# Accumulating scatters into the output in place of a combining stage, in a graph attention and mixture-of-experts kernel

## The edit

The gates are computed during the routing and travel with each routed row, as the second gate and the difference of the two. In the tiles VectorE picks the gate and multiplies the result by it, and GpSimd adds the scaled rows into the output itself, by a scatter that accumulates. Each of these waits until the one before it has landed, since a token can be in two tiles. The attention's result `xs` is stored to the output during the routing, as what the scatters add to. The table of results, its load and the combining are gone.

```diff
-    RWD = DIM + 2
-    R_TOK, R_FIRST = DIM, DIM + 1
+    RWD = DIM + 4
+    R_TOK, R_FIRST, R_W1, R_DW = range(DIM, DIM + 4)
...
@@ SyncE, during the routing
+            for c in range(NCH):
+                sp.wait_ge(S["residual"], 2 * c + 2)
+                first = c * CB
+                blocks = CB if c + 1 < NCH else CB - 1
+                sp.dma_start(out[first * P:(first + blocks) * P, :].rearrange("(b p) d -> p b d", p=P),
+                             xs[:, first:first + blocks, :]).then_inc(S["out_begun"], 16)
+            sp.dma_start(out[(NB - 1) * P:N, :], xs[0:TAIL, NB - 1, :]).then_inc(S["out_begun"], 16)
...
@@ SyncE, after the tiles
-            for k in range(TR):
-                sp.wait_ge(S[f"stored{k}"], 16 * (NT // TR))
-            for c in range(NCH):
-                ge(sp, S["combined"], TOP * CB * (c - 1))
-                sp.dma_start(yg[c % 2][:, :, :], results_of[:, c * CB:(c + 1) * CB, :]).then_inc(S[f"yg_ready{c % 2}"], 16)
-            for c in range(NCH):
-                sp.wait_ge(S["combined"], TOP * CB * (c + 1))
...
+            sp.wait_ge(S["stored"], 16 * NT)
@@ GpSimd, the tiles
+            pool.wait_ge(S["out_begun"], 16 * (NCH + 1))
             for t in range(NT):
                 pool.wait_ge(S["y_copied"], t + 1)
-                nc.gpsimd.indirect_dma_start(results_dram, bass.IndirectOffsetOnAxis(dest[:, t:t + 1], 0),
-                                             yt[t % TR][:, :], None).then_inc(S[f"stored{t % TR}"], 16)
+                ge(pool, S["stored"], 16 * t)
+                nc.gpsimd.indirect_dma_start(out, bass.IndirectOffsetOnAxis(dest[:, t:t + 1], 0), yt[t % TR][:, :], None,
+                                             bounds_check=N - 1, oob_is_err=False, compute_op=ALU.add).then_inc(S["stored"], 16)
@@ VectorE, slots of a chunk
+                dve.wait_ge(S["gate_exp"], 2 * c + 2)
+                did(V.tensor_scalar(g_sum[:, :], g_exp[:, :], 1.0, None, ALU.add))
+                settle()
+                did(V.reciprocal(g_first[:, :], g_sum[:, :]))
+                settle()
+                did(V.tensor_tensor(g_second[:, :], g_first[:, :], g_exp[:, :], ALU.mult))
+                settle()
+                did(V.tensor_copy(hn[:, bass.ds(c * CB, CB), R_W1:R_W1 + 1], g_second[:, :].unsqueeze(2)))
+                did(V.tensor_tensor(hn[:, bass.ds(c * CB, CB), R_DW:R_DW + 1], g_first[:, :].unsqueeze(2), g_second[:, :].unsqueeze(2), ALU.subtract))
                 settle()
                 V.tensor_copy(slot[:, bass.ds(c * CC, CC)], slotf[:, :]).then_inc(S["slot_ready"], 1)
@@ VectorE, a tile
+                V.scalar_tensor_tensor(more[k][:, :], xt[k][:, R_FIRST:R_FIRST + 1], texp[:, bass.ds(t, 1)],
+                                       xt[k][:, R_DW:R_DW + 1], ALU.is_equal, ALU.mult).then_inc(S["more_ready"], 1)
+                ge(dve, S["y_copied"], t - TR + 1)
+                V.tensor_copy(dest[:, bass.ds(t, 1)], xt[k][:, R_TOK:R_TOK + 1])
+                dve.wait_ge(S["more_ready"], t + 1)
+                V.tensor_tensor(gate[k][:, :], more[k][:, :], xt[k][:, R_W1:R_W1 + 1], ALU.add).then_inc(S["dest_ready"], 1)
...
-                ge(dve, S[f"stored{k}"], 16 * i)
-                V.tensor_tensor(yt[k][:, :], bank[5 + k][:, 0:DIM], b2s[:, bass.ds(ex * DIM, DIM)], ALU.add).then_inc(S["y_copied"], 1)
+                V.tensor_tensor(ysum[k][:, :], bank[5 + k][:, 0:DIM], b2s[:, bass.ds(ex * DIM, DIM)], ALU.add).then_inc(S["y_summed"], 1)
+                dve.wait_ge(S["y_summed"], t + 1)
+                ge(dve, S["stored"], 16 * (t - TR + 1))
+                V.tensor_scalar(yt[k][:, :], ysum[k][:, :], gate[k][:, 0:1], None, ALU.mult).then_inc(S["y_copied"], 1)
...
@@ ScalarE, the routing
+            def gates(c):
+                act.wait_ge(S["router"], c * ROUTER + 2 * CB + 4)
+                ge(act, S["slots"], c * SLOTS)
+                A.activation(g_exp[:, :], behind[:, :], ACT.Exp).then_inc(S["gate_exp"], 1)
+
+                A.activation(warm[:, :], ones[:, 0:1], ACT.Sqrt).then_inc(S["gate_exp"], 1)
+
             roots(0)
             normed_turned(0)
-            with act.Fori(1, NCH) as c:
+            for c in range(1, NCH):
                 roots(c)
                 normed_turned(c)
-            act.wait_ge(S["route_act"], 1)
-            A.activation(e1[:, :], e1[:, :], ACT.Exp).then_inc(S["route_act"], 1)
+                gates(c - 1)
+            gates(NCH - 1)
```

More of the change, by code:

```diff
@@ L104, in gnn_ffn @@
     TR = 3
-    RWD = DIM + 2
-    R_TOK, R_FIRST = DIM, DIM + 1
+    RWD = DIM + 4
+    R_TOK, R_FIRST, R_W1, R_DW = range(DIM, DIM + 4)
     REGION = NB * P + P
     NULL = NX * REGION
-    DUMP = TOP * NB * P
     CC = CB * TOP
@@ L116, in gnn_ffn @@
     routed_dram = nc.dram_tensor("routed_rows", (NULL + P, RWD), F32, kind="Internal").ap()
-    results_dram = nc.dram_tensor("expert_results", (DUMP + TOP * NT, DIM), F32, kind="Internal").ap()
-    results_of = results_dram[0:DUMP, :].rearrange("(b p n) d -> p b (n d)", p=P, n=TOP)
     rec_groups = rec_dram[LEAD:LEAD + NSLOT, :].rearrange("(g p j) r -> g p (j r)", p=P, j=G)
@@ L245, in gnn_ffn @@
         hn = sb("hn", [P, NB, RWD])
-        w0 = sb("w0", [P, NB])
-        w1 = sb("w1", [P, NB])
         slot = sb("slot", [P, NC], I32)
@@ L252, in gnn_ffn @@
         fill_i = sb("fill_i", [1, NX], I32)
-        dest_sum = [sb(f"dest_sum{n}", [P, 1]) for n in range(TR)]
-        spare = sb("spare", [P, NT])
+        more = [sb(f"more{n}", [P, 1]) for n in range(TR)]
+        gate = [sb(f"gate{n}", [P, 1]) for n in range(TR)]
         dest = sb("dest", [P, NT], I32)
@@ L269, in gnn_ffn @@
         topi = sb("topi", [P, CB, 8], U32)
-        tops = sb("tops", [P, NB, TOP])
+        behind = sb("behind", [P, CB])
+        g_exp = sb("g_exp", [P, CB])
+        g_sum = sb("g_sum", [P, CB])
+        g_first = sb("g_first", [P, CB])
+        g_second = sb("g_second", [P, CB])
+        warm = sb("warm", [P, 1])
         topf = sb("topf", [P, CC])
-        e1 = sb("e1", [P, NB])
         hit = sb("hit", [P, NX, CC])
@@ L298, in gnn_ffn @@
         hidT = [sb(f"hidT{n}", [P, HID]) for n in range(TR)]
+        ysum = [sb(f"ysum{n}", [P, DIM]) for n in range(TR)]
         yt = [sb(f"yt{n}", [P, DIM]) for n in range(TR)]
-        yg = [acc[:, n * CC * DIM:(n + 1) * CC * DIM].rearrange("p (q d) -> p q d", q=CB) for n in range(2)]
         ffn.close()
@@ L312, in gnn_ffn @@
             acc_done init_ready ex_w ex_small rowc token_no residual den prep prep_act norm_ready hnT_done
-            xnT_ready logit_done router hit_ready counted slots slot_ready route route_act filled zrows_ready sent0
-            xt_ready0 xt_ready1 xt_ready2 tx_done xt_copied dest_summed dest_ready h_done h_summed gelu_done th_done hT_copied
-            y_done y_copied stored0 stored1 stored2 yg_ready0 yg_ready1 combined out_done""".split()
+            xnT_ready logit_done router hit_ready counted slots slot_ready route gate_exp filled zrows_ready sent0
+            xt_ready0 xt_ready1 xt_ready2 tx_done xt_copied more_ready gate_ready dest_ready h_done h_summed gelu_done th_done hT_copied
+            y_done y_copied stored out_begun y_summed out_done""".split()
         S = {n: sem(n) for n in names}
-        SLOTS, ROUTE = 7, 18
+        SLOTS, ROUTE = 12, 18
         PREP, HALF = 6 * CB + 3, 2 * CB + 1
@@ L570, in _ @@
             nc.gpsimd.memset(inner1[:, :, 0:1], 0.0).then_inc(S["rowc"], 1)
-            nc.gpsimd.iota(spare[:, :], [[TOP, NT]], base=DUMP, channel_multiplier=0,
-                           allow_small_or_imprecise_dtypes=True).then_inc(S["token_no"], 1)
-            nc.gpsimd.iota(hn[:, :, R_TOK:R_TOK + 1], [[TOP * P, NB], [0, 1]], base=0, channel_multiplier=TOP,
+            nc.gpsimd.iota(hn[:, :, R_TOK:R_TOK + 1], [[P, NB], [0, 1]], base=0, channel_multiplier=1,
                            allow_small_or_imprecise_dtypes=True).then_inc(S["token_no"], 1)
@@ L586, in _ @@
                 pool.wait_ge(S["residual"], 2 * c + 2)
-            pool.wait_ge(S["token_no"], 2)
+            pool.wait_ge(S["token_no"], 1)
             for c in range(NCH):
@@ L988, in router @@
                 settle()
-                did(V.tensor_copy(tops[:, bass.ds(c * CB, CB), :], top[:, :, 0:TOP]))
+                did(V.tensor_tensor(behind[:, :], top[:, :, 1], top[:, :, 0], ALU.subtract))
                 did(V.tensor_copy(topf[:, :].rearrange("p (q n) -> p q n", n=TOP), topi[:, :, 0:TOP]))
@@ L1063, in _ @@
             assert at[0] == ROUTE, at[0]
[L1064 to L1070, removed]
             dve.wait_ge(S["ex_w"], 16 * (KD + MH + 2))
@@ L1099, in copy_results @@
                 dve.wait_ge(S["dest_ready"], t + 1)
-                ge(dve, S[f"stored{k}"], 16 * i)
-                V.tensor_tensor(yt[k][:, :], bank[5 + k][:, 0:DIM], b2s[:, bass.ds(ex * DIM, DIM)], ALU.add).then_inc(S["y_copied"], 1)
-            dve.wait_ge(S["token_no"], 2)
```

(6 more changed lines are left out.)

## The program it belongs to

```python
logits = xn @ Wr + br                       # xn: (3125, 256), 8 experts
top_vals, top_idx = top_k(logits, 2)
w = softmax(top_vals)                       # two gates for each token
y = 0
for e in range(8):
    h = gelu(xn @ W1[e] + b1[e])            # 256 -> 512
    y = y + (h @ W2[e] + b2[e]) * w_full[:, e]   # 512 -> 256; w_full is 0 for experts not chosen
out = x + y                                 # x: the output of the attention layer
```

## Where the time went without the edit

| what | value |
|---|---|
| median of 3 runs | 1963.36 us (1961.98 to 1964.62) |
| the profiled execution's own time | 1961.78 us |
| span of its profile | 1960.0 us |
| busy share of the span: TensorE, VectorE, GpSimd, ScalarE | 75%, 66%, 56%, 34% |
| granted TensorE clock, 1680 to 1900 us | 1.00 |

### Profiler output for the unedited kernel

How to read it: one execution, slowest core, us unless ns; L and a number is a source line. 1 busy time by engine, 2 the same in 40 slices (tenths; PEclk the granted TensorE clock), 3 DMA queues, 4 the chain that set the end, 5 groups by cost and what they waited for, 6 DMA issues and landing times.

```text
span 1960.0 us, 41151 instructions
## 1 busy us (share of the span) xinstructions
PE 1470.5 (75%) x9029; PEld 1120.1 (57%) x9030; DVE 1301.4 (66%) x4361; ACT 666.0 (34%) x2265; POOL 1102.9 (56%) x1111
## 2 busy tenths in 40 slices
PE   5877877777873788888888888888875343999991
PEld 4756656656662666666666666666654242656560
DVE  6566666656665788888888888888776773444444
ACT  4333232322322444444444444444332111222220
POOL 1077777777777666666666666676552554121210
PEclk9976666666665999999999999999998556999996
DMA  9911111111112666666666666666995322111116
GB/s 263 349 34 33 37 32 33 38 32 33 38 32 73 175 175 172 172 172 173 173 172 170 171 175 173 166 179 166 150 149 89 137 77 98 57 57 56 58 49 207
DMA packets 142323, 235.10 MB, mean 120 GB/s; under 512 B 53045, under 2 KB 99770, under 8 KB 141914
## 3 DMA queue, kind: packets, MB, share of 16 engines
q0 software_dynamic: 53776, 155.75, 30.8%
q1 hardware_dynamic: 88522, 79.06, 13.9%
HBM read 180.79 MB, written 53.92 MB: 120 GB/s over the span
## 4 chain that ended last, share of the span: by engine, by line
PE 32%; issue 20%; DVE 19%; POOL 12%; DMA 8%; ACT 5%; DVEq 3%; ACTq 0%; POOLq 0%; SPq 0%
POOL sorted_edges L539 11%; PE bank L1594 6%; PE bank L1610 5%; PE bank L1480 5%; PE bank L1477 5%; DVE cc L835 4%; PE bank L1474 4%; DMA kv<-kv_table,rec 3%; ACT ke L1251 3%; DMA sorted_edges<-recb,pos 3%; PE bank L1352 3%; DVEq L882 2%; DVE prod L829 2%; DVE same L739 2%; PE bank L1487 2%
## 5 line engine op out<-in xcount | busy, mean ns | idle before, releaser
L557 POOL DMA_INDIRECT kv<-kv_table,rec x564 | 564.6, 1001 | 301.1 <-issue 249.1
L539 POOL DMA_INDIRECT sorted_edges<-recb,pos x392 | 400.9, 1023 | 211.7 <-issue 116.0
L1510 PE MATMUL bank<-wv,ohw 128*128 128x272 f32 x1128 | 298.9, 408 | 1.5 <-DVE wv L876 1.5
L1510 PEld LDWEIGHTS bank<-wv,ohw 128*128 128x128 f32 x1128 | 204.2, 191 | 39.1 <-DVE wv L876 1.6
L1251 ACT ACTIVATE ke<-bank 128x256 f32<-128x256 f32 x282 | 92.9, 381 | 375.1 <-PE bank L1480 375.1
L1474 PE MATMUL bank<-Wrpe,eaT 116*128 116x256 bf16 x564 | 111.0, 279 | 116.7 <-issue 85.0
L600 POOL DMA_INDIRECT expert_results<-yt,dest x57 | 54.4, 955 | 224.2 <-DVE yt L1101 224.2
L876 DVE TENSOR_TENSOR wv<-kv,wv 128x1024 f32<-128x1024 f32 x141 | 172.9, 1226 | 0.0
L1477 PE MATMUL bank<-q_tab,ohT 128*128 x846 | 142.1, 276 | 0.0
L1480 PE MATMUL bank<-kv,identb 128*128 128x256 bf16 x846 | 141.4, 277 | 0.0
L1416 PEld LDWEIGHTS bank<-cnt,loBT 128*128 128x128 f32 x784 | 130.4, 260 | 9.2 <-issue 9.1
(11 more groups left out here) (243 smaller groups left out, 3174.3 us busy)
## 6 DMA issues: line engine op xcount, KB each, us to landing
sorted_edges<-padrec SPq DMA_DIRECT2D x47, 366.0 KB
rec<-sorted_edges SPq DMA_DIRECT2D x141, 122.0 KB
kv<-kv_table,rec POOLq DMA_INDIRECT x564
xt<-routed_rows SPq DMA_DIRECT2D x57, 129.0 KB, 2.1
acc<-expert_results SPq DMA_DIRECT2D x5, 1280.0 KB, 7.1
sorted_edges<-recb,pos POOLq DMA_INDIRECT x392, 2.2
W1s<-in_L_ffn_W SPq DMA_DIRECT2D x2, 2048.0 KB, 15.3
W2s<-in_L_ffn_W SPq DMA_DIRECT2D x4, 1024.0 KB, 9.5
```

The source lines that it names most:

```text
L539: nc.gpsimd.indirect_dma_start(rec_dram, bass.IndirectOffsetOnAxis(pos[k][:, j:j + 1], 0), recb[k][:, j, :], None).then_inc(S[f"scat{k}"], 16)
L557: nc.gpsimd.indirect_dma_start(kv[k][:, j, :], None, kv_dram, bass.IndirectOffsetOnAxis(rec[k][:, j, F_T:F_T + 1].bitcast(I32), 0)).then_i ...
L1510: mm = T.matmul(bank[7][:, 0:AW], oh32[k][:, :], wv[k % 2][:, j, :, :].rearrange("p h d -> p (h d)"), start=(j == 0), stop=(j == G - 1))
```

## On the chip

Change in run time: -0.95%.

| | kernel before | changed kernel |
|---|---|---|
| median of 4 runs each | 1962.68 us | 1943.38 us (1942.72 to 1948.2) |
| the profiled execution's own time, and its span | 1961.78 us, 1960.0 us | 1948.2 us, 1946.4 us |

The ratio of the times, estimated from the single runs, is 0.9905, with a 95% interval of 0.9888 to 0.9923. By the medians (quotient 0.9902) the change makes the kernel 19.3 us faster.

A forecast was written before the change was run, and what follows sets the result against it. TensorE was taken to pace the tiles at 4.65 us each. Last scatter at 1918.7 + 10.8 + 0.5 = 1930.0, landing at 1934, plus 1.8 and 1.6 us, gave 1937 us, between 1929 and 2030.

The forecast's parts named there:

- The stage after the last landing, 38.2 us, goes: End of kernel: combining and output stores, from the last scatter's landing at 1921.8 to 1960.0 us, are all removed, 38.2 us.
- the span ends when the last scatter lands, about 4 us after its start: End of kernel: last scatter begins at 1930.0 us and lands about 4 us later, at 1934, with nothing counted behind it.
- The gates hold up each of four chunks by 2.7 us, 10.8 in all: Routing: 1.3 us waiting for ScalarE plus four small VectorE operations make 2.7 us a chunk, about 10.8 us for four.
- 1.3 was forecast: Routing: VectorE waits 1.3 us a chunk, as gates come at about 1582.2 us and slots are summed at 1580.92.
- The fifth chunk's gates hid, as forecast: Routing: the fifth chunk's delay hides behind scatters that GpSimd still has to issue, so only four chunks cost time.
- An accumulating scatter takes 4.0 to 4.6 us from start to start and fits into a tile's 4.65: Expert tiles: each scatter waits for the previous landing; 4.0 to 4.6 us in all, assumed without a row, fits the tile.
- The 0.3 us that the prediction took from a landing to the next start: Expert tiles: about 0.3 us passes between one scatter's landing and the next one's start on GpSimd.
- VectorE's multiplication delays only the last tile, by 0.5 us: Expert tiles: VectorE's extra multiplication fits into its idle time and delays only the last tile, by about 0.5 us.
- The strongest way to the other side: Expert tiles: accumulating scatters over 5.1 us apart set the end; at 5.5 us, 1988 us; chance of slower overall 0.37.

## Review

### Why the prediction was right on the side and near the size, and missed the program's end

The change makes the kernel faster because the stage that stood alone at its end is gone: from the start of the last scatter to the end of the span the kernel before takes 41.3 us and the changed one 8.7, a gain of 32.6 us. Of this, 9.9 us go back in the routing and 3.1 in the tiles, and 19.7 us are left; by the medians 1962.68 us became 1943.38. With the combining left out of the kernel before, and nothing else of the change but the early stores, the kernel took 1936.78 us beside 1967.64, a gain of 30.9 us, so that is the main cause.

The prediction was 1937 us, and its range of 1929 to 2030 held the result. Its steps:

- *The stage after the last landing, 38.2 us, goes, and the span ends when the last scatter lands, about 4 us after its start.* The work of the stage does go. What stands in its place was the failed step: the prediction put nothing behind the last landing. That landing was seen 2.7 us after the scatter's start, at 1940.4 us, but GpSimd's closing drain, the instruction with which its program ends, ran on to 1946.2 and the span to 1946.4. The 5.8 us between SyncE's own close at 1940.6 and the span's end are the missing term. In the kernel before the drain, 10.3 us long, ended at 1928.8, under the combining. With GpSimd of the kernel before made to wait for the last store before its program ended, so that no transfer was under way, the drain still took 9.1 us, and the kernel became 8.3 us slower (ratio 1.0042, 1.0027 to 1.0056; 9.2 us by the medians).
- *The gates hold up each of four chunks by 2.7 us, 10.8 in all.* Right. The chunks went from 17.1 to 19.76 us, and the routing grew by 9.9 us. VectorE waited 1.44 us for ScalarE (1.3 was forecast). With the gates replaced by a constant the chunks were 17.1 us apart and the routing 10.5 us shorter. The fifth chunk's gates hid, as forecast: its slots were written at 1638.5 us, while GpSimd's scatters of routed rows ran on to 1656.5. The wait comes from two table loads of 1.28 us in each chunk, for the exponential and back for the root. The Trainium skill, in "ScalarE: Activation LUTs", section "Table sets: the hidden batching unit", puts these functions in different sets, so that going from one to the other needs a load; the trace agrees, with a load ahead of each. The prediction, like the diff, lets VectorE wait for both; but the exponential was written 0.1 us before the slots were summed, and the whole wait of 1.44 us was for the load of the root's table and the activation behind it, which the gates do not need. A wait for the exponential alone was not run.
- *An accumulating scatter takes 4.0 to 4.6 us from start to start and fits into a tile's 4.65.* It fitted only just: landing takes 3.8 us in the median, and where the landing before was the last thing that GpSimd waited for, 24 times of 57, starts were 4.39 to 4.71 us apart, 4.65 in the median. No row had shown this term, so that it came out at the tile's pace and not above it was in part luck. The 0.3 us that the prediction took from a landing to the next start was too short: the changed kernel's last scatter, for which VectorE was the last that GpSimd waited for, began 0.78 us after VectorE's end, against 0.27 before. Three tiles took 13.98 us against 13.95 before. With the adding left out and all else kept, landing took 2.4 us and those waits were gone; from the first scatter to the last it took 258.3 us, as in the kernel before (258.0), against 259.9 with the adding. So the adding cost about 1.6 us. The time did not show it (ratio to the kernel before 0.9903 against 0.9905), because the closing drain was 1.6 us longer behind scatters that only write.
- *VectorE's multiplication delays only the last tile, by 0.5 us.* The multiplication's own delay is right, at 0.46 us, but the tiles as a whole take 3.1 us longer. In the last tile another 0.5 us come from the scatter, which begins 0.78 us after VectorE's end instead of 0.27. The scatter that only writes showed the same 0.8 us, so it is not the adding; that form keeps the bounds check, which the scatter of the kernel before did not have, but no run left the check out by itself. With 1.6 us for the adding that makes 2.6 of the 3.1 us. The rest is no more than this stretch differs among three kernels that have the tiles of the kernel before unchanged (274.0 to 275.3 us).

The terms close the gap between forecast and result: +5.8 for the drain, +2.6 for the tiles (3.1 against 0.5), -0.9 for the routing (9.9 against 10.8) and -1.1 for the last landing (2.9 until SyncE closes, against 4) make +6.4, and the median is 6.4 us above the forecast. That it fits to a tenth is luck, since the terms come from one profile of each kernel, and the runs of the changed kernel lie 5.5 us apart.

The strongest way to the other side, a chain of more than 5.1 us a scatter, did not come about. That the scatters are chained follows from tokens that stand in two tiles. The Trainium skill, in "DMA: Bandwidth & Descriptors", section "Rules for kernel authors", says that nothing holds the bytes between an accumulating transfer's read and its write, so that another write that lands in between, another addition's too, is lost. No run here shows it, since all of them that accumulate kept the chain.

### What to carry to other kernels

Ask of a stage at the end of a kernel what it covers up, and not only how long it takes: here the combining hid the closing drain of an engine that had finished long before, and removing it gained 31 us where the rows promised 38. Chained transfers cost little while one period, landing and restart included, stays within the pace of the stage that feeds them; here the period was 4.4 to 4.7 us beside a tile of 4.65, which cost about 1.6 us over 57 tiles and leaves a faster tile no room, though no run had one. Work that rides along with an earlier stage, as the gates do here, is free only if its waits end before that stage's own: this one came 1.4 us too late in four chunks, and with its own small operations cost 10.5 us. Look at which count such a wait names: here it named the activation that only brings the old table back.

### What the runs showed of the hardware

- GpSimd's closing drain took 8.7 us behind accumulating scatters, 10.3 behind plain ones, and 9.1 with every transfer landed. Counted from the end of the last scatter on GpSimd, which the drain's record covers, it ran 9.1 us behind plain scatters too, and 6.9 behind accumulating ones. VectorE's took 0.4 to 2.0 us, SyncE's 0.01. What sets its length is not shown.
- An indirect scatter of 128 rows of 1 KB with bounds check occupied GpSimd for 1.56 us when it accumulates and for 0.98 us when it writes; the median landing after the issue was 3.8 against 2.4 us. The plain one of the kernel before, without bounds check, took 0.95 us and began 0.27 us after its input was ready, where both others began 0.8 us after it.
